# First adjacency product of a fused graph and expert block: the layer norm's moments, mean, variance and root earlier in each round of four blocks, and block 1's low halves ahead of block 2's sums

**Profile.** The page is one execution under the profiler, slowest core; times in us unless marked ns, Lnnn a source line. Parts: engine busy times, 40 slices in busy tenths (PEclk is TensorE's granted clock), DMA queues, the critical chain, the costliest instruction groups (busy, mean ns, idle before and its releaser), DMA issues.

```text
span 678.9 us, 15256 instructions
## 1 busy us (share of the span) xinstructions
PE 630.4 (93%) x4993; PEld 364.7 (54%) x4993; DVE 471.1 (69%) x1035; ACT 374.6 (55%) x692; POOL 177.4 (26%) x205
## 2 busy tenths in 40 slices
PE   0799899999988999999988999999999999999995
PEld 0244444444433444444434477776776777767772
DVE  4888987768774555678878399878855655555553
ACT  1667646669886777677756224656543334233331
POOL 2234443222210000003325244000122544353422
PEclk9899999999999999999999999999999999999999
DMA  8999980984868887777678966994396878678651
GB/s 347 418 420 416 419 333 3 226 209 151 243 196 277 261 272 276 261 224 239 214 256 261 198 181 168 237 230 126 73 198 146 182 197 187 187 177 191 167 137 32
DMA packets 107552, 151.67 MB, mean 223 GB/s; under 512 B 64735, under 2 KB 64735, under 8 KB 103393
## 3 DMA queue, kind: packets, MB, share of 16 engines
q1 hardware_dynamic: 91728, 117.74, 57.9%
q0 software_dynamic: 6960, 20.99, 10.6%
q10 hardware_dynamic: 8800, 12.09, 6.2%
HBM read 119.57 MB, written 19.16 MB: 204 GB/s over the span
## 4 chain that ended last, share of the span: by engine, by line
PE 56%; issue 28%; DVE 6%; DMA 6%; POOL 3%; ACT 0%; POOLq 0%; DVEq 0%; SPq 0%; ACTq 0%
PE bank L1626 20%; PE bank L1654 19%; DMA region<-in_adj_t 6%; PE bank L1503 5%; PE bank L1504 5%; PE bank L1505 5%; DVE region L1086 2%; DVE region L1082 1%; POOL rb L692 1%; POOL hb L699 1%; DVE region L1110 1%; DVE work L1106 1%; PE bank L1639 0%; DVE work L1341 0%; DVE work L1351 0%
## 5 line engine op out<-in xcount | busy, mean ns | idle before, releaser
L1654 PE MATMUL bank<-region,work 128*128 (+1 forms) x624 | 141.2, 379 | 1.9 <-DVE work L1351 1.9
L966 ACT ACTIVATE work<-work 128x512 f32<-128x512 f32 x78 | 48.5, 621 | 146.8 <-DVE work L1341 146.8
L1503 PE MATMUL bank<-zreg,work 128*128 (+1 forms) x256 | 97.8, 382 | 9.9 <-DVE work L1272 7.2
L1626 PE MATMUL bank<-zreg,region 128*128 128x128 f16 x1728 | 100.9, 219 | 0.0
L1626 PEld LDWEIGHTS bank<-zreg,region 128*128 (+1 forms) x1728 | 98.2, 98 | 4.5
L1504 PE MATMUL bank<-zreg,work 128*128 (+1 forms) x256 | 97.8, 382 | 0.0
L1505 PE MATMUL bank<-zreg,work 128*128 (+1 forms) x256 | 97.8, 382 | 0.0
L1503 PE MATMUL bank<-region,work 128*128 128x512 f16 x192 | 74.1, 386 | 25.4 <-DVE region L1110 25.3
L1654 PEld LDWEIGHTS bank<-region,work 128*128 128x128 f16 x624 | 58.9, 97 | 67.2 <-issue 4.3
L836 ACT ACTIVATE junk<-work 128x512 f16<-128x512 f32 x116 | 72.8, 627 | 24.8 <-DMA work<-in_w 17.8
L1351 DVE SCALAR_TENSOR_TENSOR work<-work 128x512 f16<-128x512 f32 x78 | 53.5, 692 | 39.4 <-ACT work L973 39.2
(11 more groups left out here) (163 smaller groups left out, 912.3 us busy)
## 6 DMA issues: line engine op xcount, KB each, us to landing
work<-in_w SPq DMA_DIRECT2D x58, 512.0 KB, 4.4
region<-in_adj SPq DMA_DIRECT2D x16, 1024.0 KB, 10.7
region<-in_adj_t SPq DMA_DIRECT2D x16, 1024.0 KB, 7.5
work<-in_adj_t SPq DMA_DIRECT2D x32, 384.0 KB, 4.4
zreg<-s_scratch SPq DMA_DIRECT2D x24, 256.0 KB, 4.3
xb<-in_w SPq DMA_DIRECT2D x10, 512.0 KB, 4.3
zreg<-in_x SPq DMA_DIRECT2D x4, 1024.0 KB, 9.8
h_scratch<-hb POOLq DMA_DIRECT2D x16, 256.0 KB, 4.1
```

The costliest lines, as they stand in the source:

```text
L966: nc.scalar.activation(h1[:, cols], pre[:, cols], ACT.Silu).then_inc(h1_ok, 1)
L1503: nc.tensor.matmul(dst, a_hi, b_hi, start=start, stop=False, skip_group_check=True)
L1626: last = nc.tensor.matmul(ps_h[b][f // 4][:, (f % 4) * P:(f % 4 + 1) * P], w, ht[n % RING][:, c:c + P], start=(f % 4 == 0 and d == 0 and h ...
L1654: last = nc.tensor.matmul(ps_y[b][:, :].rearrange("p (d c) -> p d c", d=DB), h1hl[:, b, h, f * P:(f + 1) * P], w, start=(f == 0 and h == 0 ...
```

**Timings so far.**

| | value |
|---|---|
| time, median of 3 runs | 681.33 us |
| the profiled execution's own time | 680.55 us |
| its span in the profile | 678.9 us |
| TensorE busy | 630.4 us (93%) |
| VectorE busy | 471.1 us (69%) |
| ScalarE busy | 374.6 us (55%) |
| GpSimd busy | 177.4 us (26%) |
| TensorE idle before the products' first matmuls (line 1503), last released by the low halves of u (line 1110) | 25.3 us, 19.2 us of it before block 0 |
| loads of `adj`, median from issue to landing | 10.7 us |
| loads of the transpose, median from issue to landing | 7.5 us |

**Computes.**

```python
x = x + _L0_gnn_ref(_layernorm(x), adj, adj)       # x: 2048 x 512, adj: 2048 x 2048
x = x + _L0_ffn_ref(_layernorm(x)[None], ...)      # shared expert and one of 8, ternary weights

def _L0_gnn_ref(x, Coefficient2, A):
    adj = adjacent_mat((A + A.T) * 0.5)            # S = A + A.T + 2*I, scaled by dinv on both sides
    return (Coefficient2 @ adj) @ x                # computed as Coefficient2 @ (adj @ x)

def adjacent_mat(adj):
    adj = adj + jnp.eye(adj.shape[0])
    deg = jnp.sum(adj, axis=1)
    dinv = jnp.where(deg > 0, deg ** (-0.5), 0.0)
    return dinv[:, None] * adj * dinv[None, :]
```

**Modification.** VectorE takes `x_mean` one block sooner (after the sums that open the third block instead of the fourth), and `x_var` ahead of the round's last sums instead of behind them. ScalarE takes the moments to match: four after the round's first block, three after the second, one after the third. GpSimd takes `x_root` ahead of the round's last degree root and identity. In round 0, VectorE takes the low halves of block 1 ahead of the sums of block 2, as it did before for block 0 alone. No pass is added and none is removed.

```diff
@@ GpSimd
                 for s in range(UNROLL):
+                    if s == UNROLL - 1:
+                        x_root(i + 1)
                     degree_root(UNROLL * i + s + 1, (s + 1) % 2)
                     add_identity(UNROLL * i + s + 1)
-                x_root(i + 1)
@@ ScalarE
-            BEFORE = {3: (6, 7)}
-            AFTER = {0: (0, 1, 2), 1: (3,), 2: (4, 5)}
+            AFTER = {0: (0, 1, 2, 3), 1: (4, 5, 6), 2: (7,)}
...
-                    if not last:
-                        for k in BEFORE.get(s, ()):
-                            x_moment(i + 1, k)
                     high_s(UNROLL * i + s, s, isinstance(i, int) and i == 0 and s < 2)
                     high_u(i, s)
@@ VectorE
-                    first = isinstance(i, int) and i == 0 and s == 0
+                    first = isinstance(i, int) and i == 0 and s < 2
                     if first:
                         lows(j, s)
+                    if not last and s == 3:
+                        x_var(i + 1)
                     if more:
                         sums_of(j + 1, (s + 1) % UNROLL)
-                    if not last and s == 2:
+                    if not last and s == 1:
                         x_mean(i + 1)
-                    if not last and s == 3:
-                        x_var(i + 1)
                     if not first:
                         lows(j, s)
```

**Estimate beforehand.** Behind the start-up, loads, VectorE's chain of one block and TensorE nearly tie in the first product. Only block 12's wait counted: 681.33 - 0.81 = about 680.5 us, range 679.2 to 681.9 in 8 of 10 cases.

**Effect.** Run time stayed within half a per cent, down by 0.28%.

The change takes 679.39 us (median of 20 runs) against 681.23 us before (20 runs beside them). The ratio is 0.9972, 95% interval 0.9959 to 0.9985: 0.28% faster, or 1.9 us with 1.0 to 2.8 us allowed. Taken again beside three other kernels, with 12 runs against 35, the same change gave 0.9993, 0.9978 to 1.0008 (experiment 4). Single runs of one kernel differ by 3 to 7 us, so place and size are better read from the stages of the traces.

The account below looks back on a forecast made before the run.

Parts of the forecast that it names:

- one wait of TensorE before block 12: First product: VectorE waited 1.09 us for GpSimd's root of x, costing TensorE 0.81 us; the earlier root removes that stall.
- Within 0.2%: Whole kernel: time after the change within 0.2% of before, chance 0.65; faster by more 0.25, slower by more 0.10.
- block 1's move gains nothing: First product: block 1 can start about 2.4 us sooner, but TensorE then waits before block 2; counted as nothing.
- what is won ahead of block 8 is lost there: Block 8's chain starts with block 9's sums, which waited 0.97 us for the transpose; loads are saturated at 419 GB/s; counted nothing.
- no load would matter behind that point: At block 12 no load came after VectorE's wait for the root, and TensorE has no further wait in this product.
- The way to the other side: Block 2's sums free the transpose buffer some 2 us later; blocks 4 and 8 up to 2 us later, about 682.5 us.
- moments 3 to 6 of the layer norm fit into ScalarE's idle time: First product: moving moments 3 to 6 forward on ScalarE should fit in its idle time; no size given.

Follow-up runs that it names:

- experiment 4: The whole change again, against the kernel before, on the chip of the three other experiments: medians 678.44 us against 679.98 us, ratio 0.9993 (0.9978 to 1.0008).
- the x part alone: Whole change with block 1's low halves back behind block 2's sums, keeping earlier moments, mean, variance and root, against the kernel before: 678.27 against 679.98 us, ratio 0.9983.

**Why the prediction was right, and which term was mis-sized.**

The prediction was 680.5 us, 0.8 us faster, all of it from one wait of TensorE before block 12 of the first product's 16 blocks; measured were 679.39 us against 681.23 us. The range, 679.2 to 681.9 us, held it, by 0.19 us at its lower end. "Within 0.2%" had been called likeliest; the first comparison came out beyond that (0.28% faster, interval 0.15% to 0.41%), its repetition inside (0.07% faster, from 0.22% faster to 0.08% slower). The place of the gain was forecast for the right reason. That the first 1.8 us still fell into the range is in part luck: the stage got only 0.99 us shorter in the traces, and no further gain was found.

- **The main cause: at the end of the third round of four blocks VectorE no longer waits for GpSimd's root of x.** That wait was 1.09 us on VectorE and showed as 0.81 us of idle time on TensorE before block 12. With the earlier order in the third round alone the kernel took 0.9986 of the time before (0.9972 to 1.0), and from block 8's first matmul to the next stage it took 36.62 us instead of 37.61 us. The same 36.62 us came out in all four traces that have the third round's earlier order, with or without the rest of the change, and 38.38 us (108.86 - 70.48) in the one with block 1's move alone, where the wait before block 12 stayed at 1.03 us and one of 0.37 us before block 11 came on top.

- **The mis-sized term: the wait before block 12 was put at its 0.81 us of shown idle time, and it costs 0.97 us.** TensorE's timeline of before ends block 11 like this, and block 12's first matmul starts at 91.56 us:

```profile
90.16 0.38 PE L1504 MATMUL bank<-region,work 128*128 128x512 f16 x1
90.37 0.38 PE L1505 MATMUL bank<-region,work 128*128 128x512 f16 x1
```

  From 90.37 to 91.56 us are 1.19 us, and in the stream the starts are 0.22 us apart (0.21 in these two rows) though each matmul shows 0.38 us. So 1.19 - 0.22 = 0.97 us were lost; the idle time counts only from the shown end of the matmul ahead, which overlaps its successor in the stream. That is the 0.99 us of the traces to 0.02 us. The trace with block 1's move alone agrees: its two waits are 0.37 and 1.03 us of idle time, from start to start they lose 0.54 and 1.19 us, 1.73 us together, and its 38.38 us are 1.76 us more than 36.62. The Trainium skill says in "Perfetto Trace Analysis", section "Tensor Engine Instruction (MATMUL, LD_WEIGHTS)", that the profiler estimates a matmul's end instead of observing it. The rows here agree as far as they go, with 0.38 us shown and 0.22 us from start to start.

- **That block 1's move gains nothing, as TensorE then waits before block 2 instead: right.** The 2.79 us before block 1 became 3.38 us before block 2, and with block 1's move alone the time was 1.0001 of before (0.9987 to 1.0014).

- **That what is won ahead of block 8 is lost there, as block 8's chain starts with a load: right.** VectorE reached block 9's sums sooner, yet its wait for the transpose to land grew from 0.97 to 2.49 us with the x part alone, and block 8 started at 70.08 to 70.48 us in five traces, 69.86 us before. The loads at 64 to 69 us run at 419 GB/s before and 423 GB/s after. Why TensorE is the slower one behind block 8 can be estimated: its seven blocks in 36.62 us are 5.2 us each, and two loads of 1024 KB at 421 GB/s are 5.0 us; ahead of that point loads of x of 1024 KB shared the queue, the last of them issued at 50.56 us in the trace of before.

- **That no load would matter behind that point: right for the change, with little to spare.** With the third round's order alone VectorE still waited 0.21 us for the transpose of block 14, and TensorE did not wait. With block 1's move alone VectorE waited 0.86 us for the transpose of block 12, and TensorE 0.37 us before block 11.

- **The way to the other side, loads that run dry because block 2's sums free the transpose buffer later, happened only in part, at about a fifth of its price.** It had been put at up to 2 us. With block 1's move in the kernel the loads fell from 407 to between 370 and 378 GB/s at 29 to 34 us, about 0.4 us of loading; without the move, but with the rest of the change in all rounds or in the third alone, they kept 407 and 408 GB/s. That this delayed TensorE is not shown: counted from block 0's start, block 8 started after 50.81, 50.84 and 51.17 us with the move, after 50.86 and 50.98 us without it, and after 50.65 us before. The times are too wide to show a few tenths of a us.

- **That moments 3 to 6 of the layer norm fit into ScalarE's idle time: right where it counts.** In the third round the next high halves began at 76.25 us, right behind the last of three moments, 75.30 us before; counted from block 8 that is 0.33 us later. VectorE did not wait for them.

What stays open is whether the change brings more than the 0.99 us of the third round. The four ratios with that round's order (0.9972, 0.9983, 0.9986, 0.9993) have a mean of 0.9984, 1.1 us less, which leaves little room, though three of them share the same 35 runs of the kernel before; and no wait in the traces shows a second gain.

**What to carry to other kernels.**

Here a stall ahead of a point that a saturated stream of loads fixes was worth nothing, and the same stall behind the last such point was worth nearly its full length on the bounding engine (1.09 us on VectorE, 0.97 us on TensorE). Of three nearly equal stalls of VectorE at the rounds' ends (1.00, 1.10 and 1.09 us) only the third paid, so look for the last wait for a load before weighing the order of small operations. When TensorE's wait is priced, take the distance of the starts less that of the stream, not the idle time shown.

**What was not expected of the hardware.**

GpSimd's root of four values took longer where it now stands, beside VectorE's sums. Timeline of GpSimd, before and after, and VectorE's sums that ran beside it after:

```profile
85.36 1.02 POOL L636 TENSOR_TENSOR r<-r,power 128x4 f32<-128x4 f32 x1
```
```profile
80.90 1.97 POOL L636 TENSOR_TENSOR r<-r,power 128x4 f32<-128x4 f32 x1 [0.17 <-DVE r L1062]
```
```profile
80.76 1.23 DVE L1079 SCALAR_TENSOR_TENSOR region<-region 128x1024 f32<-128x1024 f32 x1
81.91 1.22 DVE L1083 SCALAR_TENSOR_TENSOR region<-region 128x1024 f32 x1
```

It took 1.02 us with VectorE waiting for it, and after the change 1.97 us, from 0.14 us behind the start of the first sums pass; that pass makes way for the next at 81.91 us, and the root ends 0.96 us behind that. It looks as if the root did not run until the first pass was over; only its span shows it, as no engine waited for it, and no run tested it. The Trainium skill, "SBUF — State Buffer", section "SBUF: two separate sides", has a port pair that a VectorE instruction with two inputs in SBUF and a GpSimd one that reads SBUF lock against each other for a whole instruction, the other one blocked. The delay of the root agrees with it; that VectorE's second pass kept its 1.22 us beside the root's last 0.96 us does not. The delay costs nothing here, since the scales at 85.67 us come 2.8 us behind the root's end. Where a small GpSimd operation lies on the path, a gap of VectorE is worth a try as its place.
